# Another order of work inside the attention period of a pre-norm transformer layer

**Trace summary.** How to read it: one execution, slowest core, us unless ns; L and a number is a source line. 1 busy time by engine, 2 the same in 40 slices (tenths; PEclk the granted TensorE clock), 3 DMA queues, 4 the chain that set the end, 5 groups by cost and what they waited for, 6 DMA issues and landing times.

```text
span 2766.1 us, 35048 instructions; the slowest of 8 cores (2758.6 to 2766.1 us)
## 1 busy us (share of the span) xinstructions
PE 2660.6 (96%) x13323; PEld 1235.9 (45%) x13472; DVE 751.1 (27%) x1464; ACT 536.4 (19%) x1013; POOL 156.4 (6%) x296
## 2 busy tenths in 40 slices
PE   6998888888999999999999999999999999999999
PEld 3544444444444444444444444444444444444444
DVE  4517777777444211111111011111111111101111
ACT  3425555555322200001111000000000011100000
POOL 0000000000000100000000000000000000000000
PEclk9999999999999999999999999999999999999999
DMA  8500010303644684444444667664444444446661
GB/s 214 161 7 16 17 24 9 54 1 78 153 159 167 163 150 77 76 77 76 77 77 76 137 130 144 137 129 85 76 77 77 76 77 76 77 77 137 127 124 55
DMA packets 72939, 257.61 MB, mean 93 GB/s; under 512 B 8388, under 2 KB 8900, under 8 KB 66244
## 3 DMA queue, kind: packets, MB, share of 16 engines
q0 software_dynamic: 43584, 159.40, 34.3%
q1 hardware_dynamic: 29192, 95.94, 10.3%
HBM read 376.95 MB, written 37.75 MB: 150 GB/s over the span
## 4 chain that ended last, share of the span: by engine, by line
PE 89%; DVE 3%; issue 3%; ACT 2%; DMA 2%; DVEq 0%; ACTq 0%; POOL 0%; POOLq 0%
PE pb L603 22%; PE pb L615 22%; PE pb L643 22%; PE pb L490 7%; PE pb L475 5%; PE pb L432 2%; PE pb L446 2%; PE pb L519 2%; DVE stats L713 2%; ACT ex L836 1%; PE pb L521 1%; DVE pb L711 1%; ACT q L819 1%; DMA wvt_sb<-wvt 1%; PE pb L507 1%
## 5 line engine op out<-in xcount | busy, mean ns | idle before, releaser
L603 PE MATMUL pb<-xn2T,wr 128*128 128x512 bf16 x2816 | 622.1, 379 | 1.1 <-DVE x L685 1.1
L615 PE MATMUL pb<-xn2T,wr 128*128 128x512 bf16 x2816 | 622.1, 379 | 0.0
L603 PEld LDWEIGHTS pb<-xn2T,wr 128*128 128x128 bf16 x2816 | 275.4, 98 | 333.6 <-issue 1.5
L615 PEld LDWEIGHTS pb<-xn2T,wr 128*128 128x128 bf16 x2816 | 275.6, 98 | 331.9
L893 ACT ACTIVATE silu<-pb,gs_sb 128x512 f32<-128x512 f32 x176 | 120.8, 687 | 1385.9 <-PE pb L603 1385.9
L643 PE MATMUL pb<-wr,h_a 128*128 128x512 bf16 x1510 | 331.1, 379 | 3.7 <-DVE h_b L755 2.4
L475 PE MATMUL pb<-xnT,wqb 128*128 128x512 bf16 x975 | 235.4, 380 | 55.7 <-ACT q L819 53.5
L643 PE MATMUL pb<-wr,h_b 128*128 128x512 bf16 x1248 | 275.9, 379 | 1.7
L643 PEld LDWEIGHTS pb<-wr,h_a 128*128 128x128 bf16 x1536 | 150.1, 98 | 183.7 <-issue 2.9
L755 DVE SCALAR_TENSOR_TENSOR h_a<-pb,us_sb,silu 128x512 bf16<-128x512 f32 x96 | 72.1, 751 | 587.8 <-PE pb L615 587.8
L490 PE MATMUL pb<-wot,ao 128*128 128x512 bf16 x997 | 223.9, 381 | 6.1 <-DMA wot<-wot 2.5
(11 more groups left out here) (67 smaller groups left out, 1451.7 us busy)
## 6 DMA issues: line engine op xcount, KB each, us to landing
wr<-gt POOLq DMA_DIRECT2D x88, 512.0 KB, 5.0
wr<-ut POOLq DMA_DIRECT2D x88, 512.0 KB, 5.0
wr<-dnt POOLq DMA_DIRECT2D x88, 512.0 KB, 5.0
xb<-xo SPq DMA_DIRECT2D x16, 1024.0 KB, 10.1
x<-xo SPq DMA_DIRECT2D x16, 1024.0 KB, 5.0
x1spill<-x SPq DMA_DIRECT2D x16, 1024.0 KB, 4.7
x1r<-x1spill SPq DMA_DIRECT2D x64, 256.0 KB, 14.5
out<-osb SPq DMA_DIRECT2D x64, 256.0 KB, 10.8
```

The source lines that it names most:

```text
L603: ins = e.matmul(ph(4 * (i % 2) + grp), lhsT=wring[w % NSLOT][:, 128 * dc:128 * dc + 128], rhs=xn2T[grp][:, :, dc, :], start=(dc == 0), st ...
L615: ins = e.matmul(ph(4 * (i % 2) + 2 + grp), lhsT=wring[(w + 1) % NSLOT][:, 128 * dc:128 * dc + 128], rhs=xn2T[grp][:, :, dc, :], start=(dc ...
```

**Timings so far.**

| what | value |
|---|---|
| three timed runs | 2767.79, 2913.22, 3214.21 us |
| the profiled execution | 2767.61 us |
| its span, slowest core | 2766.1 us |
| cores of that execution | 2758.6 to 2766.1 us, granted clock 0.996 to 0.998 |
| TensorE busy | 2660.6 us, 96% |
| VectorE busy | 751.1 us, 27% |
| ScalarE busy | 536.4 us, 19% |

**Computes.**

```python
def attention(x):                      # 16 heads of 128, 4 key/value heads
    q, k, v = x @ wq.T, x @ wk.T, x @ wv.T
    scores = einsum('bhtd,bhsd->bhts', q, k_full) / np.sqrt(HEAD_DIM)
    mask = (k <= q) & ((k < SINK) | (k >= q - WINDOW + 1))   # SINK 4, WINDOW 256
    out = einsum('bhts,bhsd->bhtd', masked_softmax(scores, mask), v_full)
    return out @ wo.T

def ffn(x):                            # INTER = 5632
    hdn = silu((x @ gate_w.T) * gate_s) * ((x @ up_w.T) * up_s)
    return (hdn @ down_w.T) * down_s

x = x + attention(layernorm(x))        # x: 4 x 4096 x 2048, float32
x = x + ffn(layernorm(x))
```

**Modification.** TensorE's first chunks stop half a chunk earlier. In each period the first half of the filler's place now takes the second half of the previous filler, then comes the second score pair, then the transposes, then the first half of the next filler, and then P times V. VectorE takes the first row maximum ahead of the second normalisation of the period before, the second row maximum ahead of the copy of the transposes, and the residual addition of an output chunk between the two. ScalarE starts a period with the copy of P times V of two periods before and the copy of the query chunk that has just ended, ahead of the exponents.

```diff
--- before.py
+++ after.py
@@ -541,20 +541,21 @@
             else:
                 project_o(f - 64, part)
 
-        for c in range(LEAD):
+        for c in range(LEAD - 1):
             project_q(c, 0)
             project_q(c, 1)
-        e.wait_ge(xt_done, NB)
+        project_q(LEAD - 1, 0)
         for p in range(UNITS):
             scores(p, 0)
-            filler(p, 0)
+            filler(p - 1, 1)
+            scores(p, 1)
             if p:
                 p_transposes(p - 1, 0)
                 p_transposes(p - 1, 1)
-            scores(p, 1)
-            filler(p, 1)
+            filler(p, 0)
             if p:
                 p_times_v(p - 1)
+        filler(UNITS - 1, 1)
         p_transposes(UNITS - 1, 0)
         p_transposes(UNITS - 1, 1)
         project_o(LEAD, 0)
@@ -727,10 +728,14 @@
                                     s_rec[k][:, j:j + 1]).then_inc(pr_done, 1)
 
         for p in range(UNITS + 1):
+            if p < UNITS:
+                row_max(p, 0)
             if p:
                 normalise(p - 1, 1)
+            if p + LEAD > 64:
+                add_o(p + LEAD - 65)
             if p < UNITS:
-                row_max(p, 0)
+                row_max(p, 1)
             if p:
                 e.wait_ge(ptp_done, 2 * (p - 1) + 1)
                 if p >= 3:
@@ -738,10 +743,7 @@
                 e.tensor_copy(ptb[(p - 1) % 2][:, :, 0:2, :], ptv[:, :, 0:2, :]
                               ).then_inc(pt_dve, 1)
             if p < UNITS:
-                row_max(p, 1)
                 normalise(p, 0)
-            if p + LEAD >= 64 and p < UNITS:
-                add_o(p + LEAD - 64)
         for m in range(LEAD, 64):
             add_o(m)
 
@@ -844,14 +846,15 @@
             e.copy(ptb[u % 2][:, :, 2:4, :], ptv[:, :, 2:4, :]).then_inc(pt_act, 1)
 
         for p in range(UNITS):
+            if p >= 2:
+                ao_out(p - 2)
+            if p + LEAD - 1 < 64:
+                q_out(p + LEAD - 1)
             exponents(p, 0)
             if p:
                 pt_out(p - 1)
             exponents(p, 1)
-            if p + LEAD < 64:
-                q_out(p + LEAD)
-            if p:
-                ao_out(p - 1)
+        ao_out(UNITS - 2)
         pt_out(UNITS - 1)
         ao_out(UNITS - 1)
```

**Effect.** The edit saved 1.4% of the run time.

The changed kernel took 2729.0 us (four runs, 2728.73 to 2730.30). The kernel before took 2767.41 and 2767.79 us. The ratio is 0.9862 with a 95% interval of 0.9838 to 0.9885: 1.4% faster, where 1.5% (2727 us) was forecast. The forecast was counted from 2767.6 us.

A forecast was written before the change was run, and what follows sets the result against it. TensorE was taken to bound the attention period: 50 us of query-copy waits less 3 for small waits and 6 for the full mask gives 41 us, from 2767.6 to about 2727 us, between 2715 and 2750.

The forecast's parts named there:

- the main cause: Attention stage: TensorE waits for ScalarE to empty the query chunk's PSUM bank; nearly all of 49.9 us goes.
- TensorE's own period: Ordinary attention period: TensorE's time without the wait for the query copy, 7.83 - 0.73, about 7.1 us.
- the charge for VectorE's chain: VectorE's chain plus P times V, about 7.1 us, level with TensorE: 3 us for small waits, 6 for full-mask periods.
- small waits: Attention periods: VectorE's chain and TensorE are level, so 3 us in all come back.
- the full mask: 12 periods with the full mask: VectorE's chain is 0.54 us longer in each, 6 us back.
- The output-projection periods: Periods with output projection, and the weight load there: may cost or give 2 us.
- The other side: VectorE and ScalarE lock into a loop, every period about 8.1 us, kernel about 2785 us; no separate chance given.

The follow-up runs named there:

- the kernel with the early copy: The changed kernel with one move on VectorE: its copy of the transposes goes ahead of the second maximum; 2717.8 us.

**Why the prediction was right, and which of its steps failed.**

The time was right: 2727 us forecast, 2729.0 us measured. The direction, the size and the main cause hold. That the sum came so close is partly luck: two steps of it failed, TensorE's own period and the charge for VectorE's chain, and their errors nearly cancelled. Without VectorE's new order the change gains 53.6 us (2767.6 to 2714.0), where 50 were forecast; VectorE's new order costs 15.0 us, where 3 for small waits and 6 for the full mask were charged.

**The main cause.** TensorE's waits for ScalarE's copy of a query chunk fell from 49.9 us to 0.5 us, and the kernel from 2767.6 to 2729.0 us. With only that copy moved one place earlier on ScalarE, ahead of the second exponents, and all else as before, the kernel took 2732.1 us and the waits on one core fell from 48.2 to 1.5 us. So the wait was the cause, and no other part of the change is needed for the bulk of the gain.

**Why it was a whole period's limit and not a mere pause.** The copy stood behind the second exponents, they behind the second maximum, this behind the second score pair, and the pair behind filler and transposes, which waited for the copy. The timeline of the kernel before shows this round:

```profile
402.73 0.34 PE L507 MATMUL pb<-kvb,q 128*128 128x384 bf16 x1
...
403.10 0.17 PE L509 MATMUL pb<-kvb,q 128*128 128x4 bf16 x1
...
403.12 1.89 PE L475 MATMUL pb<-xnT,wqb 128*128 128x512 bf16 x7
403.37 0.70 DVE L711 TENSOR_TENSOR pb<-pb,mk 128x512 f32<-128x512 f32 x1 [0.55 <-PE pb L509]
...
405.29 0.58 ACT L836 ACTIVATE ex<-pb,stats 128x388 bf16<-128x388 f32 x1 [1.33 <-DVE stats L713]
...
406.43 0.59 ACT L819 ACTIVATE q<-pb 128x512 bf16<-128x512 f32 x1
...
408.89 0.33 PE L519 MATMUL pb<-idb,pr 128*128 128x128 bf16 x3
...
410.56 0.34 PE L507 MATMUL pb<-kvb,q 128*128 128x384 bf16 x1
```

It runs from a second score pair at 402.73 us over its mask at 403.37, its exponents at 405.29, the copy at 406.43, the filler at 407.16 and the transposes at 408.89 to the next second pair at 410.56: 7.83 us, exactly the period. Three kernels break or shorten it in different ways: with the copy ahead of the second exponents (2732.1 us, this one move alone); with the second score pair ahead of the transposes, together with VectorE's new order, and each chunk whole in its period as before (2734.8 us); and with the chunk ending half a period earlier, together with ScalarE's new order (2720.1 us). The prediction argued only that the copy would have about 2 us instead of none. That was sound for the change, but not the whole rule: with the chunks whole, the same work stands between a chunk's end and the next write as before, and yet only 2.9 us of waits were left.

**The first step that failed: TensorE's own period.** The prediction took it as 7.83 less the 0.73 us of idle time in the row, 7.10 us. It is 6.96 us, as the changed kernel with VectorE's old order shows. A matmul's row in this stream lasts 379 ns, but from the first of eight, of 512 columns each, to the start of the work behind them it is only 1.74 us, 0.217 us for each. Idle time in a row is counted from the end of the row before. In the lines above, the narrow score matmul at 403.10 has a row of 0.17 us, and the filler behind it starts 0.02 us after it, with nothing to wait for. A wait at this place therefore reads some 0.14 us too short: 7.83 - 6.96 = 0.87 us was the true cost of the wait in that period. The Trainium skill, "Perfetto Trace Analysis", section "Tensor Engine Instruction (MATMUL, LD_WEIGHTS)", says that the end times of TensorE are estimated and not observed; the trace agrees, since rows of 379 ns start 0.217 us apart.

**The second: VectorE's chain taken as level with TensorE.** The prediction summed the chain from first score pair to the end of VectorE's copy to about 6.0 us, added 1.06 us of P times V, found the 7.1 us level with TensorE, and charged 3 us. The total was nearly good, 7.17 us measured, but by parts that make up for each other: the copy ended 5.75 us after the first score pair (401.83 to 407.58), and P times V started 0.36 us behind that end, which the sum had at nothing. Against TensorE's true 6.96 us, 7.17 is not level, it is the limit, by 0.21 us in every ordinary period. With VectorE's old order and all else of the change kept, the kernel took 2714.0 us: the new order costs 15.0 us, of which 11.2 are the copy of the transposes behind the second maximum (2717.8 us with that one move undone) and 3.8 the second normalisation behind the first maximum. TensorE's rows show only about 12 us of waits for VectorE, in 20 places; in an ordinary period P times V has no idle time in its row, but starts 1.88 us after the filler instead of 1.74.

**The full mask.** Forecast: 0.54 us more per period in 12 periods, 6 us. Measured: 7.72 against 7.17 us, 0.55 more. Yet the kernel before also had about 0.27 us more in such periods (8.10 against 7.83), so only half of that was given back by the change.

**The output-projection periods.** Four of them take 8.56 us, 1.4 more than ordinary ones. The residual addition and its statistics (0.68 and 0.69 us) now stand ahead of the second maximum and of the copy, which would account for it; no run tests this alone. On core 1 of the kernel before the same stretch had periods of 7.62 to 9.08 us and one of 10.91, with a wait for the output weights. The last five periods sum to 43.7 us before and 42.2 us after; the prediction's "may cost or give 2 us" held.

**The other side.** The forecast's fear was a loop of about 8.1 us between VectorE and ScalarE. The change does not have it: its ordinary periods are 7.17 us. The same 8.1 us had been expected for the kernel with only the query copy moved, and there a round of the loop took 7.03 us. Most of the difference is in the two pairs of exponents, counted as 1.56 and 1.7 us, where a pair takes 1.23.

**What to carry to other kernels.**

When an engine waits a fixed time in every period, follow the release backwards through all engines until the chain returns to its start: if its length equals the period, an edit that breaks the round can collect the gain, and the smallest one may do (here one move on one engine gave 35.5 of 38.6 us). Then test each further move by itself: here splitting the chunks and an earlier score pair gave more (down to 2714.0 us), and VectorE's new order took 15.0 us back. In these kernels the 0.69 us copy out of PSUM, which P times V waits for, was better placed ahead of the second maximum. For TensorE take the bound of a period from starts of matmuls, not from a period less the idle time in its rows.

**What the runs showed of the hardware.**

A wait ahead of a matmul can be invisible in the matmul's rows. The changed kernel lost 0.15 us per ordinary period to VectorE's late copy (7.17 against 7.02 us), while the matmul row has no idle time; the weight load ahead of it shows 0.45 us of "issue" where the kernel with the early copy shows none. But a load's idle time is no measure of the cost: in the changed kernel with VectorE's old order it is 0.25 us in a period that loses nothing (6.96 us), and sums to 21.5 us over 60 loads, against 37.6 over 63 in the changed kernel, both on core 1. The distance between starts of matmuls tells the three apart: 1.73 us from the filler to P times V with the old order, 1.74 with the early copy, 1.88 in the changed kernel.

The exponents with an accumulated sum leave two rows, an activation of 0.58 us and a read of the accumulator of 0.20 us, but two such pairs take 1.23 us and not 1.56: the read starts 0.46 us after the activation's start, and the next activation 0.56 us after it.
